# ScalarE instead of SyncE issues the loads of adapter weights, rows, biases and input from the third batch on

**Profiler page.** One profiled execution on the slowest core, in us unless ns is written; L12 is line 12 of the kernel. 1 busy time (PEld: TensorE's weight loads), 2 busy tenths in 40 slices (PEclk: granted clock), 3 DMA queues, 4 the chain that ended last, 5 costly groups with the idle time before them and its releaser, 6 DMA issues.

```text
span 1754.1 us, 25760 instructions
## 1 busy us (share of the span) xinstructions
PE 1646.0 (94%) x7522; PEld 738.2 (42%) x7522; DVE 1323.9 (75%) x2017; ACT 939.2 (54%) x2079; POOL 859.3 (49%) x1088
## 2 busy tenths in 40 slices
PE   3869989899999999999999999999999999999997
PEld 1334434344444444444444444444444444444443
DVE  6897778687876868778775886978777697877433
ACT  4444445466555555665465565556555465665441
POOL 2444546465544645555453655646554474644112
PEclk9979989999999999999999999999999999999999
DMA  9155474877546576565656556675757457575422
GB/s 312 49 115 114 93 148 110 197 134 149 124 92 134 115 157 121 130 146 106 145 109 147 109 113 144 119 161 126 162 101 151 82 117 164 112 136 108 84 55 54
DMA packets 555267, 221.22 MB, mean 126 GB/s; under 512 B 503490, under 2 KB 520162, under 8 KB 552440
## 3 DMA queue, kind: packets, MB, share of 16 engines
q1 hardware_dynamic: 552576, 212.24, 57.5%
q10 hardware_dynamic: 2552, 7.34, 1.1%
HBM read 80.04 MB, written 16.78 MB: 55 GB/s over the span
## 4 chain that ended last, share of the span: by engine, by line
PE 44%; DVE 20%; issue 11%; POOL 9%; DMA 6%; ACT 5%; SPq 3%; DVEq 0%; POOLq 0%; ACTq 0%
PE phi L1161 17%; PE hp L1146 16%; PE fp L1235 5%; POOL tiny L599 4%; PE fp L1120 4%; DVE xr L887 4%; DVE late L887 3%; DVE tiny L922 3%; DVE y L887 3%; DMA ft<-hl 2%; PE fp L1217 2%; DMA x3t<-hl 2%; DVE hl L887 2%; POOL lh L599 2%; POOL xr L599 1%
## 5 line engine op out<-in xcount | busy, mean ns | idle before, releaser
L1161 PE MATMUL phi<-w2s,late 128*128 128x512 f16 x3072 | 708.8, 381 | 4.9 <-DVE w2s L887 4.9
L1146 PE MATMUL hp<-w1s,x3t 128*128 128x512 f16 x3072 | 704.8, 379 | 1.9 <-ACT hp L724 1.9
L599 POOL TENSOR_TENSOR tiny<-tiny 128x1 f32<-128x1 f32 x544 | 263.9, 485 | 667.7 <-DVE tiny L891 428.1
L1161 PEld LDWEIGHTS phi<-w2s,late 128*128 128x128 f16 x3072 | 301.5, 98 | 371.8 <-issue 12.8
L1146 PEld LDWEIGHTS hp<-w1s,x3t 128*128 128x128 f16 x3072 | 300.4, 98 | 365.1 <-issue 4.3
L732 ACT ACTIVATE hp<-hp 128x512 f32<-128x512 f32 x256 | 148.9, 582 | 271.0 <-PE hp L1146 270.7
L724 ACT ACTIVATE hl<-xr 128x512 f16<-128x512 f32 x120 | 75.4, 628 | 286.8 <-DVE xr L887 278.5
L887 DVE SCALAR_TENSOR_TENSOR xr<-y,tiny,xr 128x512 f32<-128x512 f32 x128 | 171.7, 1342 | 20.9 <-issue 18.8
L887 DVE SCALAR_TENSOR_TENSOR late<-hp,late 128x512 f16<-128x512 f32 x187 | 127.6, 682 | 67.7 <-ACT late L739 67.4
L887 DVE SCALAR_TENSOR_TENSOR hl<-xr,hl 128x512 f16<-128x512 f32 x120 | 87.0, 725 | 76.8 <-ACT hl L724 76.8
L1120 PE MATMUL fp<-ft,ws 128*128 128x512 f16 (+1 forms) x396 | 94.5, 396 | 47.9 <-DMA ft<-hl 29.1
(11 more groups left out here) (144 smaller groups left out, 1817.7 us busy)
## 6 DMA issues: line engine op xcount, KB each, us to landing
xin<-in_x SPq DMA_DIRECT2D x16, 1024.0 KB
out<-xr SPq DMA_DIRECT2D x48, 256.0 KB, 3.0
wraw<-in_L_cond_W SPq DMA_DIRECT2D x32, 256.0 KB, 3.1
xin<-in_x SPq DMA_DIRECT2D x32, 252.0 KB
wraw<-in_L_cond_down_w SPq DMA_DIRECT2D x16, 256.0 KB, 2.9
wraw<-in_L_cond_up_w SPq DMA_DIRECT2D x16, 256.0 KB, 3.4
vec<-in_L_cond_ln_g SPq DMA_DIRECT2D x16, 256.0 KB, 3.9
vec<-in_L_cond_ln_b SPq DMA_DIRECT2D x16, 256.0 KB, 5.2
```

What stands on the lines that cost most here:

```text
L599: pool.tensor_tensor(out_, a, b, op).then_inc(done, 1)
L1146: last = pe.matmul(h, x3t[:, u, k, j * P:(j + 1) * P], w1s[:, v, k, cols], start=False, stop=(k == NT - 1 and u == 1), skip_group_check=is ...
L1161: last = pe.matmul(phi[:, n % 2], ht[:, q % 4, u, k], w2s[:, v, NT * fc + k], start=(fc == 0 and k == 0 and t == 0), stop=(fc == FB - 1 an ...
```

**Old kernel.**

- time, median of 2 runs: 1757.68 us (1757.28 to 1758.09)
- the profiled execution: 1755.96 us, its span 1754.1 us
- TensorE (PE) busy: 1646.0 us, 94%
- VectorE (DVE) busy: 1323.9 us, 75%
- ScalarE (ACT) busy: 939.2 us, 54%
- GpSimd (POOL) busy: 859.3 us, 49%
- granted TensorE clock: 0.983 of full
- DMA queue q1: 552576 packets, 212.24 MB, 57.5% of 16 engines' span

**Reference program.**

```python
x = x + reaction_diffusion(x, zX, zY, zR)          # stencil over rows and columns, per batch element
x = x + adapter(x, W_down[id1], W_up[id1], ...)     # relu(x @ Wd + bd) @ Wu + bu + x, layernorm: "first adapter"
x = x + adapter(x, W_down[id2], W_up[id2], ...)     # the same with other tables: "second adapter"
h = layernorm(gelu(x @ W1 + b1))                    # 512 -> 2048
phi = layernorm(h @ W2 + b2)                        # 2048 -> 512
for l in range(16):                                 # a recurrence over the batch
    s = (1 - a[l]) * s + a[l] * phi[l]
    if (l + 1) % 4 == 0:
        s = layernorm(gelu(concat(s, older_s) @ Wt + bt))
    out[l] = x[l] + s
```

**Modification.** The five helpers that load the input and the adapters' operands take the engine as an argument. SyncE calls them for the first two batches as before; for the later ones the same events of the same slots are carried out in ScalarE's program, among its other events of the slot. Waits, buffers, sizes and semaphores of the loads are the same. The transposes, the bias rows and the stores stay with SyncE.

```diff
         sums, mean = y4[0:2, :], betr
 
+        def load_x(eng, m):
+
+            wait(eng, l0x, m * NT)
+            src = x[m]
+            for dst, rws in ((xin[:, 1:NT + 1], rows_of(src)),
+                             (xin[1:P - 1, 0], src[3:D - 8:NT]), (xin[P - 1:P, 0], src[D - 5:D - 4]),
+                             (xin[0:1, 0], src[1:2]),
+                             (xin[0:P - 2, NT + 1], src[NT:D - 4:NT]), (xin[P - 2:P - 1, NT + 1], src[D - 4:D - 3]),
+                             (xin[P - 1:P, NT + 1], src[D - 2:D - 1])):
+                eng.dma_start(dst, rws).then_inc(xin_ld, 16)
+
+        def pick(eng, w):
+            return eng.value_load(ids[0:1, w % 2, w // 2:w // 2 + 1], min_val=0, max_val=n_ids[w % 2] - 1)
+
+        def load_raw(eng, w):
+
+            i = pick(eng, w)
+            wait(eng, wc_lo, w)
+            eng.dma_start(wraw[:, 0].rearrange("p (k b) -> p k b", k=NT),
+                         dn_w[w % 2][bass.ds(i, 1)].rearrange("a (k p) b -> p (a k) b", p=P)).then_inc(raw_ld, 16)
+            eng.dma_start(wraw[:, 1], up_w[w % 2][bass.ds(i, 1)].rearrange("a k d -> (a k) d")).then_inc(raw_ld, 16)
+
+        def load_vec(eng, w):
+
+            i = pick(eng, w)
+            wait(eng, xn_done, ups_before(w))
+            for n, t in enumerate((ln_g[w % 2], ln_b[w % 2])):
+                eng.dma_start(vec_of(w)[:, n], t[bass.ds(i, 1)].to_broadcast([P, D]))\
+                    .then_inc(vec1_ld if w == 1 else vec_ld, 16)
+
+        def load_up(eng, w):
+
+            i = pick(eng, w)
+            if w >= 2:
+                eng.wait_ge(relu_done, down_of(w % 2, w // 2 - 1, NT - 1))
+            wait(eng, ubl_done, min(w, 2 * SEEDED_UP))
+            if w < 2 * SEEDED_UP:
+                for n, t in enumerate((up_b[w % 2], ln_b[w % 2])):
+                    eng.dma_start(ubr[2 * n:2 * n + 2], t[bass.ds(i, 1)].to_broadcast([2, D])).then_inc(ubr_ld, 16)
+            else:
+                wait(eng, us_done, (w - 2 * SEEDED_UP) * NT)
+                eng.dma_start(ub[:, :], up_b[w % 2][bass.ds(i, 1)].to_broadcast([P, D])).then_inc(ubr_ld, 16)
+            eng.dma_start(dnb[:, w % 2:w % 2 + 1], dn_b[w % 2][bass.ds(i, 1)].rearrange("a p -> p a"))\
+                .then_inc(dnb_ld[w % 2], 16)
...
             def event(e):
                 if e[0] == "T":
                     turn(*e[1:])
-                if e[0] == "LV":
-                    load_vec(e[1])
-                if e[0] == "LU":
-                    load_up(e[1])
+                if e[0] == "LV" and e[1] < 2 * SEEDED_UP:
+                    load_vec(sp, e[1])
+                if e[0] == "LU" and e[1] < 2 * SEEDED_UP:
+                    load_up(sp, e[1])
                 if e[0] == "RW":
                     for n, t in enumerate((b2, g2, be2, gt)):
                         sp.dma_start(rows[:, n], spread(t).to_broadcast([P, D])).then_inc(s_rows, 16)
                 if e[0] == "W1L":
                     sp.wait_ge(s_w1l, 1)
                     sp.dma_start(w1_raw[e[1]], w1[e[1] * P:(e[1] + 1) * P, :]).then_inc(s_w1ld[e[1]], 16)
-                if e[0] == "LR":
-                    load_raw(e[1])
-                if e[0] == "LX":
-                    load_x(e[1])
+                if e[0] == "LR" and e[1] < 2 * SEEDED_UP:
+                    load_raw(sp, e[1])
+                if e[0] == "LX" and e[1] <= SEEDED_UP:
+                    load_x(sp, e[1])
                 if e[0] == "BL":
                     k = e[1]
                     if k == 0:
...
             def event(e):
                 if e[0] == "W2L":
                     load_w2(e[1])
+                if e[0] == "LV" and e[1] >= 2 * SEEDED_UP:
+                    load_vec(act, e[1])
+                if e[0] == "LU" and e[1] >= 2 * SEEDED_UP:
+                    load_up(act, e[1])
+                if e[0] == "LR" and e[1] >= 2 * SEEDED_UP:
+                    act.wait_ge(s_ids, 32)
+                    load_raw(act, e[1])
+                if e[0] == "LX" and e[1] > SEEDED_UP:
+                    load_x(act, e[1])
                 if e[0] == "X":
                     t, j = e[1:]
                     act.wait_ge(tr_done, CROSS[t, j] + 1)
```

More of the change, by code:

```diff
@@ L431, in _ @@
         def _(sp):
[L432 to L475, removed]
             def turn(t, m, j):
@@ L570, in _ @@
                 sp.dma_start(ids[:, n], spread(t)).then_inc(s_ids, 16)
-            load_x(0)
+            load_x(sp, 0)
             sp.wait_ge(s_ids, 32)
-            load_raw(0)
-            load_up(0)
-            load_vec(0)
+            load_raw(sp, 0)
+            load_up(sp, 0)
+            load_vec(sp, 0)
             for n, t in enumerate((be1, g1)):
@@ L580, in _ @@
                     .then_inc(s_b1ld, 16)
-            load_vec(1)
+            load_vec(sp, 1)
             for g in sorted(SLOT):
```

**Forecast.** The prediction took TensorE, waiting in front of the down projections, to bound the kernel. It summed 1758 + 48 (issues delaying ScalarE's copies) - 8 (SyncE freed) = 1798 us, range 1758 to 1840.

**Outcome.** Run time went up by 6.5%.

The changed kernel takes 1872.44 us (2 runs, 1870.25 to 1874.63) against 1757.68 us: ratio 1.0647, 95% interval 1.0625 to 1.0669, so 6.5% slower. Its profiled span is 1868.2 us, 114.1 us more than before. The chip does the same work: 25762 instructions against 25760, 221.22 MB moved in both.

The account below looks back on a forecast made before the run.

Parts of the forecast that it names:

- What bounds the kernel: TensorE, losing time before down projections: 16.2 us waiting for adapter weights and 14.8 us for transposed input, 330 to 1740 us.
- Issues of rows and biases delay ScalarE's copies: Ahead of ScalarE's weight and last input tile copies, four issues make about 4 us; taken at 1.7 us each, 48 us.
- 28 places: Down projections in the 14 batches whose loads move; 4 us each would be 112 us, 1.7 us each was taken.
- the first place: First adapter's weight and last input tile copies: ScalarE had no slack there, TensorE idled 2.72 us for the input tile.
- The failed step: Loads of next input and raw weights, seven in all, follow where ScalarE is less pressed; no cost entered the sum.
- the whole predicted loss of 40: Whole kernel: 48 us added for delayed copies, 8 us taken off for freed SyncE, from 1758 to 1798 us.
- The credit for a freed SyncE: SyncE's transposes no longer queue behind loads, giving back at most a good part of 14.8 us; 8 us taken.

**Why the direction was right and the size wrong.**

**Main cause.** The change made the kernel 6.5% slower (1757.7 to 1872.4 us) for two reasons that add up. The larger, 64.0 us, is that the 1.5 MB load of the next input moved to a second DMA queue, where it runs beside the transpose that TensorE needs next instead of behind it. With that load alone put back the kernel took 1808.5 us. With it left on ScalarE but cut to an eighth of the data it took 1809.4 us, and left on ScalarE but issued after the transpose had landed, 1820.2 us. The smaller, 52.0 us, is the rows and biases: with them alone put back the kernel took 1820.4 us. Of these, some 35 us are the mere order of four issues and the second adapter's weight copy in ScalarE's program (1837.7 us with the copy first).

**What bounds the kernel: right.** The prediction placed the loss in front of TensorE's down projections, the first products of the adapters. The idle time there grew from 47.9 to 116.0 us and their own time from 94.5 to 129.6 us, 103 of 114 us.

**Issues of rows and biases delay ScalarE's copies: the total near, its spread and half of the mechanism not.** The prediction took 28 places at 1.7 us, 48 us. Measured were 52.0 us, but 41.5 us of them lie with the second adapter, an average of 3.0 us over its 14 places (with its rows and biases alone put back the kernel took 1830.9 us). The first adapter is left with 10.5 us, 0.75 us a place. There the issues themselves fell into a wait of ScalarE for a transpose. What its rows and biases did there instead is lengthen that wait, since they now go out beside the transpose: 7.51 us against 5.19 at the place shown, and 62.6 against 42.6 us between 330 and 1740 us. With the first adapter's rows and biases back on SyncE as well it was 41.6 us. The prediction had read the first place as the tight one and the effect as issue time alone, so the nearness of 48 to 52.0 is in part luck.

**The failed step: the load of the next input was given no price.** The prediction said that this load follows where ScalarE is less pressed and put it at nothing, which is true of ScalarE's time and beside the point. It cost 64.0 us, more than the whole predicted loss of 40. What mattered was the transfer. In the kernel before, one queue held the order: transpose at 834.21 us, input load at 836.51, and the transpose landed after 4.24 us. After the change they were issued at 875.76 and 875.82 on two queues, and the transpose took 10.47 us. The Trainium skill ("DMA: Bandwidth & Descriptors", section "Issuing engines are not separate DMA queues") states that DMAs of different issuing engines run on the same 16 DMA engines and interleave, so that a second issuing engine saves only issue time. The late landing agrees with that; no row here shows the interleaving itself. The load went out 13 times, so it cost 64.0 / 13 = 4.9 us a time on average; behind nine of the thirteen TensorE waited for the transposed input, 3.95 to 8.39 us each.

**The credit for a freed SyncE: not there.** The prediction took off 8 us for transposes that no longer queue behind loads. With the rows and biases back on SyncE, so that only raw weights and input were off it, TensorE's waits for the transposed input were 55.8 us, against 14.8 before. With the input load alone back on SyncE no such wait was left, but at the same nine places TensorE then waited for weights, 15.4 us in all where it had been 14.8 for the input. So even there nothing was gained.

**The clock, left out of the sum.** TensorE around one down projection of the changed kernel, in windows while it worked, while it idled, in the projection and after it (length, busy time of TensorE, its weight loads, VectorE, ScalarE and GpSimd, then the granted clock, DMA share and GB/s):

```profile
860.00:880.00 20.00, 19.94 (x93) 8.80 (x91) 12.70 (x21) 10.25 (x24) 10.87 (x13) 1.00 0.80 159
880.20:886.60 6.40, 0.00 (x0) 0.00 (x0) 5.08 (x8) 4.30 (x11) 2.32 (x4) 0.87 1.08 190
886.70:891.90 5.20, 5.20 (x13) 1.82 (x14) 0.00 (x0) 0.00 (x0) 0.05 (x1) 0.51 0.90 182
892.00:897.00 5.00, 5.00 (x25) 2.27 (x24) 1.35 (x2) 1.84 (x3) 1.26 (x1) 1.00 0.32 105
```

After the wait of over 6 us the granted clock was 0.51 in the down projection, the 1.2 GHz level, and its twelve matmuls took 5.26 us; the same twelve take 2.75 us at 2.4 GHz. Over the run the down projections took 35.1 us more than before, at a mean of 502 ns a matmul instead of 396. That is almost a third of the loss, and it is contained in the 64.0 and 52.0 us. One row that the prediction read had shown such a case, 4.20 us behind a wait of 2.72, and it counted only the wait.

**What to carry to other kernels.**

Before moving a load to another issuing engine, ask what stood behind what in the old queue: program order on one queue protects a small transfer that an engine waits for from a large one that nobody needs yet, and a second queue takes that protection away. The target's half-empty busy share says little; look in the timeline for the copy that comes next in its program and for the wait just ahead of it, since here the same four issues cost 3.0 us on average in front of a needed copy and 0.75 us where the engine waited anyway. Look there, too, for what the moved data runs beside. Where TensorE is the bound, a new wait can cost more than itself: here one of 5.88 us was followed by 5.28 us for matmuls that otherwise took 2.75.

**What was not expected of the hardware.**

- A transpose of one 128x512 tile pair took 10.47 us from its issue to what it released, beside a 1.5 MB load on the other queue, and 4.24 us with that load behind it in the same queue. Over both kernels the median landing of these transposes is 3.1 us.
- Smaller loads did it too, and less: beside the rows and biases of one adapter a transpose took 6.95 us, and 4.39 us with them behind it in the same queue.
- Near the load SyncE is held up as well. In the changed kernel a transpose that otherwise takes 1.23 us to issue took 5.12 us (877.87), the next 3.73 us (883.08). The kernel before has this with the load in the same queue, 3.58 us (841.34). No run tells whether that is one shared stage or the full engines.
- By the Trainium skill ("DMA: Bandwidth & Descriptors", section "Queues, rings and completion order") each DMA engine takes whole packets in turn from the queues that have work. That would fit, as the load's packets would get a turn between the transpose's many small ones (by the page of the profile q1 moved 0.3 KB a packet, q10 1.5 KB). The traces show the late landing, not the turns.
- ScalarE's queue runs ahead of its arithmetic: the first input load was issued at 875.82 us, while the engine still had four operations to do ahead of the weight copy that stands before it in the program (877.22 us). The seven issues ran to 878.57 us, and the arithmetic stood idle for 0.40 us of that.
